# Reordering the loads, the second batch's front and the key products of a fused four-layer kernel

### Which function is being tuned?

```python
def _L0_attn_ref(...):
    normed = _layernorm(x, ln_g, ln_b)
    hid = jax.nn.silu(normed @ W_h + b_h)
    v, gate = (hid[..., :HID], hid[..., HID:])
    qk = jax.nn.silu(normed @ W_qk + b_qk)
    heads = qk[..., None, :] * os_gamma + os_beta
    ...
    sim = jnp.einsum('bgid,bgjd->bgij', quad_q, quad_k) / G
    sim = sim + _rel_pos_bias(rel_emb, G, QK ** 0.5)
    attn = jax.nn.relu(sim) ** 2
    quad_out = jnp.einsum('bgij,bgje->bgie', attn, vg)
    lin_kv = jnp.einsum('bgnd,bgne->bde', lin_k, vg) / n
    lin_out = jnp.einsum('bde,bgnd->bgne', lin_kv, lin_q)
    out = gate * (quad_out + lin_out).reshape(b, n, HID)
    return out @ W_out + b_out + x
def _L1_ffn_ref(...):
    ...
    q = (xn @ w_q.T).reshape(b, s, 2, NH, KD).transpose(2, 0, 1, 3, 4)
    sim = jnp.einsum('pbnhd,hkpd->pbnhk', q, keys_p)
    scores, idx = jax.lax.top_k(sim, K)
    ...
    wd = down[indices]
```

### What was edited?

1. ScalarE's queue issues its eight loads of bias runs first and no longer issues the key weights `wqn`, `keysn`, which go to the end of SyncE's queue. SyncE's queue issues the head weights earlier and x of batches 2 and 3 after its bias runs; `bh_v` has a semaphore of its own.
2. ScalarE computes a one-column Silu ahead of its first real work.
3. VectorE normalizes batches 2 and 3 later, and `bias_parts(1, ...)` moves from before `a_gated(0, 0)` to after `a_x1(0)`; GpSimd's residual adds of batches 1 to 3 wait until that is done.
4. The projections, Silus and head scalings of batch 1 are made in the prologue instead of in and before round 1, in other PSUM banks.
5. The transposes of keys and down and the key products go to round 4. The copies out of PSUM for `wcomb`, keys and `down_t` move from VectorE to ScalarE.

```diff
@@ SyncE queue @@
-                load_x(1)
                 load(sp, "proj", v.bh_gate[:], ...)
-                load(sp, "proj", v.bh_v[:], rows(v.b_h[0:HID]))
-                load_x(2)
                 load(sp, "heads", v.gam[:], ...)
                 load(sp, "heads", v.bet[:], ...)
-                load_x(3)
+                load(sp, "values", v.bh_v[:], rows(v.b_h[0:HID]))
+                load_x(1)
                 for run in runs[len(runs) // 2:]:
                     load_run(sp, "rel", run)
+                load_x(2)
+                load_x(3)
...
+                load(sp, "keys", wqn[:], ...)
+                load(sp, "keys", keysn[:]..., ...)
@@ ScalarE @@
+                for run in runs[0:len(runs) // 2]:
+                    load_run(act, "rel_first", run)
                 load(act, "l1", v.wqkv[:], ...)
...
-                load(act, "keys", wqn[:], ...)
-                load(act, "keys", keysn[:]..., ...)
-                for run in runs[0:len(runs) // 2]:
-                    load_run(act, "rel_first", run)
+                act.wait_ge(consts.h, 1)
+                nc.scalar.activation(warm[:], v.minus_half[:], ACT.Silu)
                 arrived(act, "ln")
                 a_normed(0)
-                a_normed(1)
                 arrived(act, "proj")
                 a_qk(0)
+                a_gate(0, 0)
                 a_heads(0)
-                a_gate(0, 0)
-                a_normed(2)
                 a_val(0, 0)
                 a_val(0, 1)
                 a_gate(0, 1)
                 a_link(0)
+                a_normed(1)
                 a_kv(0)
+                a_normed(2)
+                a_qk(1)
+                a_val(1, 0)
+                a_val(1, 1)
+                a_gate(1, 0)
+                a_x1t(0)
+                a_gate(1, 1)
                 a_normed(3)
+                a_exp(0)
                 nc.scalar.copy(ident16[:], ident[:])...
-                a_x1t(0)
-                a_exp(0)
+                a_heads(1)
+                combined()
                 b_x2t(0, 0)
-                key_products()
                 b_maps(0, 0)
@@ ScalarE, rounds @@
                     b_x2t(b, 1)
-                    if a == 1:
-                        a_qk(1)
-                    if a < B:
+                    if 1 < a < B:
                         a_heads(a)
+                    if a == B:
+                        keys()
                     b_maps(b, 1)
                     b_values(b, 1)
-                    if a == 1:
-                        b_features(b, 0)
-                        a_rest(1)
...
+                    b_features(b, 0)
+                    if a == B:
+                        key_products()
                     b_value_head(b)
                     b_exp(b, 1)
+                    if a == B:
+                        down(0)
+                        down(1)
@@ GpSimd @@
-                a_residual(0)
-                wait(pool, attn_ok, 0)
+                root(a_var, a_root, a_rstd, 0, 1)
+                a_heads(1, 3)
+                a_heads(1, 1)
+
+                pool.wait_ge(rows_ok.h, 2)
                 a_residual(1)
                 a_residual(2)
                 a_residual(3)
-                root(a_var, a_root, a_rstd, 0, 1)
@@ VectorE @@
                 tables()
-                for b in range(B - 1):
-                    a_spread(b)
-                    a_xh(b)
-                arrived(dve, "proj")
+                a_spread(0)
+                a_xh(0)
+                arrived(dve, "values")
                 bias_parts(0, v.bh_v[:])
-                a_spread(B - 1)
+                a_spread(1)
+                a_xh(1)
                 maps()
-                a_xh(B - 1)
                 bias()
                 a_attn(0)
-                bias_parts(1, ...)
+                a_spread(2)
                 a_gated(0, 0)
+                a_xh(2)
                 a_gated(0, 1)
+                a_spread(3)
                 a_z(0)
                 a_z_spread(0)
-                combined()
+                a_xh(3)
                 a_x1(0)
-                down()
-                keys()
+                bias_parts(1, ...)
                 a_shift(0)
@@ TensorE @@
                 for c in range(EC):
                     a_outt(0, c)
                     a_outt_linear(0, c)
-                wait(pe, normed_ok, 2)
-                a_xht(3)
-                keys()
+                wait(pe, normed_ok, 1)
+                a_xht(2)
                 arrived(pe, "out0")
                 a_out(0)
-                down(0)
-                combine()
-                down(1)
+                a_qk(1)
+                a_val(1, 0)
+                a_val(1, 1)
+                a_gate(1, 0)
                 a_x1t(0)
+                a_gate(1, 1)
                 arrived(pe, "moe")
                 a_logits(0)
+                wait(pe, normed_ok, 2)
+                a_xht(3)
                 a_experts(0, 0)
                 a_experts(0, 1)
-                pe.wait_ge(down_ok.h, 2)
+                combine()
                 a_experts(0, 2)
-                key_products(0)
                 a_experts(0, 3)
...
                 b_x2t(0, 0)
                 b_qkv(0, 0)
-                key_products(1)
-                a_qk(1)
-                a_gate(1, 0)
-                a_val(1, 0)
-                a_val(1, 1)
                 for s in range(1, B + 1):
                     a, b = s, s - 1
                     b_x2t(b, 1)
-                    if 1 < a < B:
+                    if a < B:
                         a_link(a)
+                    else:
+                        keys()
                     b_qkv(b, 1)
-                    if a == 1:
-                        a_gate(1, 1)
-                        a_link(1)
+                    if a == B:
+                        key_products(0)
+                        key_products(1)
+                        down(0)
+                        down(1)
```

More of the change, by code:

```diff
@@ L136, in build @@
         rel_row = nc.dram_tensor("rel_row", [2 * GROUP], F32, kind="Internal").ap()
-        loaded = {n: sem("ld_" + n) for n in ("ln", "proj", "heads", "out0", "moe", "l1", "bn", "rel", "rel_first", "hankel", "peer",
+        loaded = {n: sem("ld_" + n) for n in ("ln", "proj", "heads", "out0", "moe", "l1", "bn", "rel", "rel_first", "hankel", "peer", "values",
                                               "keys")}
@@ L191, in layers @@
     QKV_BANK = (0, 1, 4, 5)
+    VAL_BANK = ((2, 3), (2, 5)) + ((2, 3),) * (B - 2)
+    GATE_BANK = ((0, 1), (6, 4)) + ((0, 1),) * (B - 2)
     S_BANK = ((4, 5, 4, 5),) * (B - 1) + ((4, 5, 0, 1),)
@@ L349, in _ @@
                 load(sp, "bn", v.bn_b[:], col(v.bn_beta))
+                load(sp, "keys", wqn[:], v.w_q.rearrange("(s p) d -> p s d", p=P))
+                load(sp, "keys", keysn[:].rearrange("p a s k -> p a (s k)"),
+                     v.keys_p.rearrange("(a h) k s d -> (h k) a (s d)", a=2))
             @block.scalar
@@ L382, in a_gate @@
                     wait(act, gate_mm, b, c + 1)
-                    nc.scalar.activation(gate_t[:, c, :], bank[c][:], ACT.Silu, bias=v.bh_gate[:, c:c + 1])\
+                    nc.scalar.activation(gate_t[:, c, :], bank[GATE_BANK[b][c]][:], ACT.Silu, bias=v.bh_gate[:, c:c + 1])\
                         .then_inc(gate_ok.h, 1)
@@ L388, in a_val @@
                     act.wait_ge(val_mm.h, 2 * b + i + 1)
-                    nc.scalar.activation(val[:, 2 * i:2 * i + 2, :], bank[2 + i][:].rearrange("p (t e) -> p t e", t=2),
-                                         ACT.Silu).then_inc(val_ok.h, 1)
+                    nc.scalar.activation(val[:, 2 * i:2 * i + 2, :],
+                                         bank[VAL_BANK[b][i]][:].rearrange("p (t e) -> p t e", t=2), ACT.Silu)\
+                        .then_inc(val_ok.h, 1)
                 def a_rest(b):
@@ L500, in b_x3t, with keys, down, combined @@
                     nc.scalar.copy(v.x3t[:, N * b:N * b + N], bank[6][:]).then_inc(x3t_ok.h, 1)
+                def keys():
+                    act.wait_ge(keys_mm.h, 1)
+                    nc.scalar.copy(keys_t[:].rearrange("p a s k -> p (a s k)"), bank[2][:]).then_inc(keys_ok.h, 1)
                 def key_products():
                     act.wait_ge(keysim_mm.h, 2)
-                    nc.scalar.copy(v.keysim[:].rearrange("p s k -> p (s k)"), bank[6][:]).then_inc(keys_ok.h, 1)
+                    nc.scalar.copy(v.keysim[:].rearrange("p s k -> p (s k)"), bank[3][:]).then_inc(keys_ok.h, 1)
+                def down(c):
+                    act.wait_ge(down_mm.h, c + 1)
+                    nc.scalar.copy(v.down_t[:, 4 * c:4 * c + 4, :].rearrange("p c k -> p (c k)"), bank[2 + c][:])
+                def combined():
+                    act.wait_ge(comb_mm.h, 1)
+                    nc.scalar.copy(v.wcomb[:], bank[5][:, 0:3 * P])
+                    nc.scalar.copy(v.wout1_t[:], bank[5][:, 3 * P:4 * P]).then_inc(comb_ok.h, 1)
                 load, rows = v.load, v.rows
```

(103 more changed lines are left out.)

24 lines of the change are left out of this document (2 added, 22 removed).

### What did one profiled run look like?

How to read it: one execution, slowest core, us unless ns; L and a number is a source line. 1 busy time by engine, 2 the same in 40 slices (tenths; PEclk the granted TensorE clock), 3 DMA queues, 4 the chain that set the end, 5 groups by cost and what they waited for, 6 DMA issues and landing times. The chain is left out here.

```text
span 558.5 us, 16056 instructions
## 1 busy us (share of the span) xinstructions
PE 401.4 (72%) x6356; PEld 279.5 (50%) x6356; DVE 473.1 (85%) x2064; ACT 302.1 (54%) x623; POOL 183.9 (33%) x209
## 2 busy tenths in 40 slices
PE   1778768887778777956543963948887778895585
PEld 1464447545555457533433323746554454655475
DVE  4576848888998997899894699999999799999992
ACT  0611176518643764414650479393977677778651
POOL 4450112963268314941440270404040304030001
PEclk9997889689969996795665695665767585758577
DMA  7220000000000000000000000000000000000000
GB/s 215 59 78 0 1 2 1 2 2 0 1 1 3 1 1 1 2 1 0 1 2 1 1 1 2 5 3 12 4 13 2 11 2 14 3 13 2 13 2 20
DMA packets 12473, 6.95 MB, mean 12 GB/s; under 512 B 3182, under 2 KB 11758, under 8 KB 12398
## 3 DMA queue, kind: packets, MB, share of 16 engines
q1 hardware_dynamic: 10566, 4.34, 2.9%
q10 hardware_dynamic: 1832, 1.58, 0.9%
HBM read 4.87 MB, written 1.05 MB: 11 GB/s over the span
## 5 line engine op out<-in xcount | busy, mean ns | idle before, releaser
L1790 ACT ACTIVATE hot_last<-iota_f,lo_last 128x128 f16<-128x128 f32 x240 | 72.7, 392 | 0.3 <-DVE lo_last L1916 0.3
L2107 PE MATMUL psum<-hot_w,hot_lo 64*128 64x8 f16 x2688 | 39.6, 164 | 36.3 <-DVE hot_lo L1940 22.9
L2107 PEld LDWEIGHTS psum<-hot_w,hot_lo 64*128 64x128 f16 x2688 | 37.7, 101 | 52.9 <-DVE hot_lo L1940 26.8
L1940 DVE TENSOR_TENSOR hot_lo<-lo_t,iota_lo 128x4096 f16<-128x4096 f16 x24 | 53.5, 2284 | 0.0
L2054 PE MATMUL psum<-x3t,down_t 128*128 128x512 f32 x64 | 45.5, 834 | 1.7 <-PEq L316 1.7
L1700 POOL TENSOR_TENSOR eq<-eq,side_f 128x1024 f16<-128x1024 f16 x14 | 29.0, 2090 | 47.7 <-DVE eq L1894 47.7
L1863 DVE FIND_INDEX8 side_i<-side,keysims 128x8 uint32<-128x32 f32 x256 | 41.5, 185 | 0.0
L1269 PE MATMUL psum<-we,x1t 128*128 128x512 f32 x64 | 40.6, 754 | 0.4 <-DVE z L855 0.4
L1708 POOL TENSOR_TENSOR rstd<-rstd,minus_half 128x2 f32<-128x2 f32 x8 | 5.7, 706 | 104.7 <-DVE rstd L1995 104.7
L2120 PE MATMUL psum<-upw,mix 128*128 128x128 f32 x256 | 37.1, 307 | 0.0
L2120 PEld LDWEIGHTS psum<-upw,mix 128*128 128x128 f32 x256 | 36.2, 225 | 0.0
(11 more groups left out here) (281 smaller groups left out, 1129.5 us busy)
## 6 DMA issues: line engine op xcount, KB each, us to landing
xall<-in_L_attn_x SPq DMA_DIRECT2D x4, 256.0 KB, 6.1
out<-o SPq DMA_DIRECT2D x8, 128.0 KB, 2.2
we<-in_L_ffn_We SPq DMA_DIRECT2D x1, 512.0 KB, 4.6
downn<-in_L_ffn_down SPq DMA_DIRECT2D x1, 512.0 KB, 5.6
upw<-in_L_ffn_up SPq DMA_DIRECT2D x1, 512.0 KB, 6.5
wh<-in_L_attn_W_h SPq DMA_DIRECT2D x1, 256.0 KB, 5.1
keysn<-in_L_ffn_keys_p ACTq DMA_DIRECT2D x1, 256.0 KB, 9.7
wqkv<-in_L_attn_w_qkv ACTq DMA_DIRECT2D x1, 192.0 KB
```

The lines of the kernel that those rows point to most:

```text
L1790: ins = nc.scalar.activation(hot_last[:, lane], iota_f[:], ACT.Abs, bias=lo_last[:, lane:lane + 1], scale=-1.0)
L1940: nc.vector.tensor_tensor(hot_lo[:, pairs], bc(lo_t[:, lanes].rearrange("p (j s) -> p j s", s=2).unsqueeze(2), [P, LB // 2, P, 2]), bc(v.i ...
L2107: ins = nc.tensor.matmul(bank[2 + q // 2 * 2 + t][:, c:c + EH], low, hot_w[half, i, lane // 2, :, lane % 2], start=(lane % (2 * LB) == 0 a ...
```

### How long did it take before?

| what | value |
|---|---|
| median of 3 runs | 560.73 us (558.07 to 564.54) |
| profiled execution, its own time | 560.26 us |
| its span | 558.5 us |
| busy share DVE / PE / ACT / POOL | 85% / 72% / 54% / 33% |
| mean granted TensorE clock | 0.755 |

### What happened to the run time?

Faster: a run takes 3.2% less time than it did.

The changed kernel takes 543.61 us (median of 4 runs, 540.18 to 544.78) against 559.59 us for the kernel before in the same comparison. The ratio is 0.9676, with a 95% interval of 0.9623 to 0.9729: 3.2% or 16 us faster. The profiled execution took 542.56 us, with a span of 540.8 us. The granted clock is given as a share of full speed: 1.00 is the upper level (2.4 GHz), 0.50 the lower one (1.2 GHz), and a figure between them is a stretch with some of each.

The account below looks back on a forecast made before the run. No engine was taken as full where the change acts; the prologue was a chain that starts late. Terms: 6 + 3 - 1 + 5 - 2 = 11 us, from 560.7 to about 549.5 us, range 541 to 557.

Parts of the forecast that it names:

- The earlier start: Prologue: ScalarE free about 6 us earlier, one table load of 1.28 us saved; 6 us gained at batch 0's attention product.
- The splitting of the map biases: Between batch 0's attention product and gating: moved behind x1 with GpSimd still, it takes about 3 us off the path.
- Four projections ahead of the transposes of x1: Prologue, TensorE: four projections of batch 1 now stand before x1's transposes and take back about 1 us.
- Round 1: Round 1: the similarities' wait (3.3 us) and ScalarE's key-product wait (3.6 us) go, partly overlapping; 5 us gained.
- the forecast's second wait: Round 1: ScalarE's wait of 3.6 us for the key products, said to hold up the copies of the maps, goes.
- The lone round: Round 4: added transposes, key products and copies stand ahead of the feature transposes on in-order lists; 2 us lost.
- The rival, 567 us: Whole kernel: round-4 standoff of ScalarE and TensorE costs 8 us, adds slow experts, bias runs hold prologue; 567 us; slower 0.05.

### Why was the prediction right on the time, and which step failed?

The change makes the kernel 16 us faster (559.6 to 543.6 us, ratio 0.9676), and 17.3 us of lead are there by the middle of round 1, at 71 us. The forecast was 11 us, 549.5 us in a range of 541 to 557 us, so the time lay inside. Three causes of similar size make the gain, and undoing each alone shows it in the trace. They are the order of ScalarE's loads (undone, the residual sum z of batch 0 is 4.6 us later), the time at which GpSimd adds residuals (undone, round 1's first low queries come 5.5 us later, counted from z), and the front of batch 1 outside round 1, that is its projections, Silus and head scalings (undone, the low queries come 5.7 us later, counted from z).

The kernels with one of the three undone took 549.7, 551.6 and 552.7 us, ratios of 0.9746, 0.9816 and 0.9832 to the kernel before. Only the interval of the last is clear of the change's own; for the other two the total cannot be told from the change's with confidence, and the cause rests on the trace, one profile each. The three add up to 15.8 us of the 17.3 us, and to 18.3 us with the 2.5 us that the place of the splitting of the map biases cost when it alone was undone. So the parts overlap somewhat, and their sum is no proof.

- **The earlier start, forecast 6 us.** Measured 5.0 us at batch 0's attention product (28.73 to 23.76 us). ScalarE's first table load moved from 15.49 to 9.62 us, since the issues of the two key weights (4.90 and 0.90 us) left its queue; the bias runs, which the forecast counted among short loads, stayed with 5.74 us. With this queue alone put back, attention product and z came 4.6 us later.
- **The splitting of the map biases, forecast 3 us at z.** The size held: the lead grew from 5.0 to 8.4 us. The reason was half of it. The prediction gave it to the new place on VectorE; the time at which GpSimd adds matters more. With the place alone undone, the way from the attention product to z was 1.7 us longer, and the kernel took 545.1 us. With only the adds held back in the kernel before, the splitting fell from 6.3 to 2.0 us and z came 2.8 us earlier. But the adds then met the normalisation of x1 (4.74 us instead of 1.11 us), and 562.4 us against 563.0 us was all that was left. The change gains because its adds run from 39.16 us, to about 46 us, beside the search for the best experts and the first expert sums; the 14 sums that start at 44.93 us take 3.70 us, the same as in the kernel before with no adds beside them.
- **Four projections ahead of the transposes of x1, forecast 1 us lost.** Between z and the expert weights 1.1 us were lost (10.2 to 11.3 us), so the size held, but by luck. The logits came as fast as before (7.4 and 7.5 us after z). ScalarE waited for TensorE's transposes of batch 3's input and copied them before it loaded the table for the experts' exponential, and VectorE waited 1.02 us for it. With the projections out of this stretch again, it took 11.8 us and that wait was 1.49 us.
- **A term that was missing: the experts.** From the weights to the first minima of round 1 it takes 15.2 us before and 12.9 us after. TensorE was granted 0.60 of its clock from 45 to 50 us and 0.72 from 50 to 55 us before, and 1.00 in the same stretches after; and it had no key products (1.87 us) between the experts'. With the key work alone moved out it took 14.1 us, with 0.50 and 0.83 in those stretches. So the key work may account for about 1.1 of the 2.4 us; the share of the clock is not isolated.
- **Round 1, forecast 5 us from two waits, measured 7.7 us. This is the step that failed.** The forecast took VectorE's 3.3 us for the similarities and, on top, ScalarE's wait of 3.6 us for the key products, with some overlap. The first was right: the wait went, and came back at 3.29 us with batch 1's front in round 1 again. The second was not VectorE's own wait, as VectorE was busy with the expert sums until 0.33 us before it needed the first copy of the maps. What the step left out was VectorE's largest wait, 3.91 us for the copy of the maps' second half, of which 0.19 us is left. Part of it hung on ScalarE's in-order list, where a table load (1.28 us), the Silu (0.69 us) and two scalings (1.52 us) of batch 1 stood ahead of the copy: it came 1.7 us after the product it copies. The larger part hung on TensorE's list, where batch 1's projections stood ahead of the second half's transposes and ended 3.1 us after their input was ready.

  With batch 1's front back in round 1 and the key work still away, ScalarE's part was the same 1.7 us, but the wait was 0.87 us and not 3.91 us; the stretch from the first minima to the low queries took 19.6 us, against 15.0 us in the changed kernel and 22.6 us before. So 4.6 of the 7.7 us belong to batch 1's front. The other 3 us are that difference of the wait.

  In that kernel TensorE did the same projections in 4.2 us (55.08 to 59.24 us) and not 5.6 us (66.16 to 71.80 us), the granted clock being 1.00 and not 0.70, and it began them 1.4 us ahead of the first minima and not 0.4 us behind them. In the kernel before they began when ScalarE had copied the values (66.01 us), which stood behind its wait for the key products. By this path the key products would have reached VectorE, and the forecast's second wait would have had a price after all. That reading is argued from the traces, not shown: with the key work alone moved the clock fell as well, from 1.00 to 0.50 between 60 and 65 us, round 1 came only 0.9 us earlier, and the wait for the second half stayed at 3.85 us.
- **The lone round, forecast 2 us lost.** Measured 1.1 us (the lead falls from 17.9 to 16.8 us), by the way foreseen: ScalarE waits 1.58 us for the key products, copies them, and the exponential that VectorE needs stands behind. With the key work alone moved, the same 0.9 us appeared.
- **The rival, 567 us,** named a standoff in the lone round, adds that slow the experts, and bias runs that still hold the prologue. None of the three came about: the lone round lost 1.1 us, the experts' sums, which read one operand from PSUM, kept their 3.70 us, and the prologue was 5.0 us ahead.

In all, the forecast of 11 us was 5 us short, mostly for the 2.7 us missing in round 1 and the 2.4 us of the experts. That the splitting and the projections came out near their forecast sizes, for a reason half right and a reason wrong, is luck.

The Trainium skill, page "SBUF — State Buffer", section "Who interferes with whom", says that VectorE and GpSimd share a pair of SBUF ports which one instruction holds to its end, that copies, casts and `tensor_scalar` can take it as well as operations with two inputs in SBUF, and that an operation with at most one SBUF input outside those modes is left alone. By that rule, the traces agree: x1 from SBUF to SBUF went from 1.11 to 4.74 us, the splitting from 2.0 to 6.3 us, and the 14 expert sums stayed at 3.70 us.

### What carries over to other kernels?

Work on an engine with idle time is not free: look at what runs beside it on the engine that shares its ports, and place it next to operations that read PSUM; to push it out of one victim's way alone may only find the next. A wait of an engine off the path is not yet a price: start from the consumer's own idle time ("idle before"), walk back through every in-order list that leads to it, and see how much each holds it up. Work of a later batch that stands in a list ahead of something another engine waits for costs up to its own length and its table loads, less the time for which that engine is busy anyway; a prologue with idle engines is the place for it. Before a few microseconds of a total are explained by an edit, compare the granted clock of the later stretches too.

### What did the runs show of the hardware?

- Four normalisations of 128x128, SBUF to SBUF, take 1.11 us alone and 4.73 and 4.74 us beside GpSimd's adds. Those adds take 1.04 and 1.26 us, as they do with nothing beside them. VectorE is not always the one that pays: beside the splitting in the kernel before some of the adds took 1.09 and 1.33 us, and with batch 1's front back in round 1, two head scalings on GpSimd took 2.45 us instead of 1.52 us beside VectorE's product of two SBUF tensors, which kept its 1.22 us.
- The granted clock of TensorE differs between kernels whose order differs little. Between 60 and 65 us it was 1.00 in the kernel before and 0.50 with only the key work moved out of the prologue, and two projections took 1.65 and 1.49 us there instead of 0.91 and 0.81 us.
- The stretch from round 1's low queries to round 2's minima took 40.4 to 40.9 us in four profiles, at a granted clock of 0.83, and 44.4 us in three others, at 0.73.
- A table load takes 1.28 us, and the Silu behind it starts 1.30 us after the load (72.61 and 73.91 us). The Trainium skill, page "ScalarE: Activation LUTs", section "What ACT_TABLE_LOAD costs", gives 1283 ns for the load, with which the trace agrees, and about 1380 ns more for a drain, which the trace does not show: the copy ahead of the load ended at 72.59 us. The measurement decides, 1.30 us a switch here.
